# GpSimd's elementwise operations in a three-layer graph network: four of 256 columns in place of two of 512

## What was changed

The helper that all of GpSimd's wide operations go through issues one operation per tile of 256 columns. The columns, the values, the order of the operations and the waits stay; the semaphore is raised by the last of the four.

```diff
-            def in_halves(dst, a, b, op):
-                for g in range(G):
-                    half = slice(g * R, (g + 1) * R)
-                    v = pool.tensor_tensor(dst[:, half, :], a[:, half, :], b if b.shape[1] == R else b[:, half, :], op)
+            def by_tile(dst, a, b, op):
+                for t in range(T):
+                    v = pool.tensor_tensor(dst[:, t, :], a[:, t, :], b[:, 0, :] if b.shape[1] == R else b[:, t, :], op)
                 return v
...
-                in_halves(b, b, across(g1_row, layer(u)), ALU.mult).then_inc(s_hb1, 1)
+                by_tile(b, b, across(g1_row, layer(u)), ALU.mult).then_inc(s_hb1, 1)
```

More of the change, by code:

```diff
@@ L1594, in skip_shift @@
                 pool.wait_ge(s_hb1, u + 1)
-                in_halves(b, b, across(shift1_row, layer(u)), ALU.add).then_inc(s_hb, 1)
+                by_tile(b, b, across(shift1_row, layer(u)), ALU.add).then_inc(s_hb, 1)
             def new_x_scale(w):
                 pool.wait_ge(s_n2, w + 1)
-                in_halves(x_home(w), x_home(w), across(g2_row, layer(w)), ALU.mult).then_inc(s_xa1, 1)
+                by_tile(x_home(w), x_home(w), across(g2_row, layer(w)), ALU.mult).then_inc(s_xa1, 1)
             def new_x_shift(w):
                 pool.wait_ge(s_xa1, w + 1)
-                in_halves(x_home(w), x_home(w), across(beta2_row, layer(w)), ALU.add).then_inc(s_xa, 1)
+                by_tile(x_home(w), x_home(w), across(beta2_row, layer(w)), ALU.add).then_inc(s_xa, 1)
             def final_sum(v):
@@ L1607, in final_sum @@
                 pool.wait_ge(s_x0[v % 2], 16 * ((v - LAST0) // 2 + 1))
-                in_halves(stage[v % 2][:], x_home(v), stage[v % 2][:], ALU.add).then_inc(s_fin, 1)
+                by_tile(stage[v % 2][:], x_home(v), stage[v % 2][:], ALU.add).then_inc(s_fin, 1)
             def x_low(w):
                 pool.wait_ge(s_xhi, w + 1)
-                in_halves(x_lo[:], x_home(w), x_hi[:], ALU.subtract).then_inc(s_xlo, 1)
+                by_tile(x_lo[:], x_home(w), x_hi[:], ALU.subtract).then_inc(s_xlo, 1)
             def last_rstd(i, g, mean_var, step, rsq):
@@ L1723, in row_beside_x0 @@
                 pool.wait_ge(s_x0[v % 2], 16 * ((v - LAST0) // 2 + 1))
-                in_halves(stage[v % 2][:], stage[v % 2][:], across(beta2_row, L - 1), ALU.add).then_inc(s_xt, 1)
+                by_tile(stage[v % 2][:], stage[v % 2][:], across(beta2_row, L - 1), ALU.add).then_inc(s_xt, 1)
             def last_final_sum(v):
```

## The program it belongs to

```python
def _L0_gnn_ref(node_features, adjacency_matrix, attn_w, attn_b, W1, b1, W2, b2, g1, beta1, g2, beta2):
    ...
    for l in range(attn_w.shape[0]):                  # 3 layers
        si = x @ attn_w[l, :d]                        # x: (32, 256, 256)
        sj = x @ attn_w[l, d:]
        scores = si[:, :, None] + sj[:, None, :] + attn_b[l]
        scores = jnp.where(scores >= 0, scores, 0.2 * scores)
        scores = jnp.where(mask, scores, -jnp.inf)
        attn = jax.nn.softmax(scores, axis=-1)
        agg = jnp.einsum('bij,bjd->bid', attn, x)
        h = layernorm(x + agg, g1[l], beta1[l])
        ff = jax.nn.gelu(h @ W1[l] + b1[l], approximate=False) @ W2[l] + b2[l]
        x = layernorm(h + ff, g2[l], beta2[l])
    return x
...
x = _layernorm(x + _L0_gnn_ref(x, adj, ...), axis=-1)
```

## The kernel as it stood

| | before |
|---|---|
| median of 3 runs | 1207.38 us (1206.14 to 1207.42) |
| profiled execution | 1205.9 us, span 1203.8 us |
| PE busy | 1174.2 us (98%) |
| ACT busy | 1016.8 us (84%) |
| DVE busy | 1008.0 us (84%) |
| POOL busy | 858.0 us (71%), 880 instructions |
| 810 to 880 us (second layer) | POOL 51.15 of 70 us, DVE 58.34, PE 70.00 |
| 950 to 1020 us (last layer) | POOL 61.63 of 70 us, DVE 62.16, PE 70.00 |
| chain that ended last | PE 85%, DVE 6%, ACT 3%, POOL 2%, issue 2% |

### Its profile

One profiled execution on the slowest core, in us unless ns is written; L12 is line 12 of the kernel. 1 busy time (PEld: TensorE's weight loads), 2 busy tenths in 40 slices (PEclk: granted clock), 3 DMA queues, 4 the chain that ended last, 5 costly groups with the idle time before them and its releaser, 6 DMA issues.

```text
span 1203.8 us, 25139 instructions
## 1 busy us (share of the span) xinstructions
PE 1174.2 (98%) x8353; PEld 831.1 (69%) x8353; DVE 1008.0 (84%) x3328; ACT 1016.8 (84%) x1844; POOL 858.0 (71%) x880
## 2 busy tenths in 40 slices
PE   5999999999999999999999999999999999999995
PEld 4776777767777776776677677777676777676664
DVE  7899989998887888788788778887888888887656
ACT  4799998788888888888888888888999999999663
POOL 1646586886766676667666766676788989987877
PEclk9799999999999999999999999999999999999998
DMA  7976445244222223333223223323343455443422
GB/s 254 235 190 154 84 124 140 49 111 93 58 54 54 53 62 54 53 57 61 58 50 60 61 55 50 64 56 65 75 99 88 100 112 97 88 106 97 100 68 71
DMA packets 248749, 107.16 MB, mean 89 GB/s; under 512 B 204936, under 2 KB 240812, under 8 KB 248620
## 3 DMA queue, kind: packets, MB, share of 16 engines
q1 hardware_dynamic: 248620, 105.57, 39.1%
HBM read 42.62 MB, written 12.58 MB: 46 GB/s over the span
## 4 chain that ended last, share of the span: by engine, by line
PE 85%; DVE 6%; ACT 3%; POOL 2%; issue 2%; DMA 1%; SPq 1%; DVEq 0%; POOLq 0%; ACTq 0%
PE f_bank L503 37%; PE f_bank L491 37%; PE xb L478 10%; PE s_bank L464 1%; POOL x_store L1584 1%; DVE bs L1160 1%; DVE junk L1079 1%; DVE g_lo L1181 1%; DMA stage<-in_adj 1%; DVE mask L1090 1%; DMA nrm<-in_L_gnn_b 1%; DVE x_store L1192 1%; ACT g_hi L794 0%; ACT e L752 0%; DVE nrm L1151 0%
## 5 line engine op out<-in xcount | busy, mean ns | idle before, releaser
L503 PE MATMUL f_bank<-w_hi,g_hi 128*128 128x256 bf16 x1528 | 416.5, 273 | 0.7 <-DVE x_store L1187 0.2
L503 PE MATMUL f_bank<-w_hi,g_lo 128*128 128x256 bf16 x1528 | 416.5, 273 | 0.0
L503 PE MATMUL f_bank<-w_lo,g_hi 128*128 128x256 bf16 x1528 | 416.5, 273 | 0.0
L1181 DVE TENSOR_TENSOR g_lo<-f_bank,g_hi 128x512 bf16<-128x512 f32 x384 | 261.3, 682 | 87.5 <-ACT g_hi L794 86.6
L786 ACT ACTIVATE f_bank<-f_bank,cols 128x512 f32<-128x512 f32 x384 | 252.4, 657 | 89.6 <-PE f_bank L491 88.8
L491 PE MATMUL f_bank<-nt_hi,w_hi 128*128 128x512 f16 x768 | 291.4, 379 | 1.0 <-DVE g_lo L1181 0.7
L491 PE MATMUL f_bank<-nt_lo,w_hi 128*128 128x512 f16 x768 | 291.2, 379 | 0.0
L491 PE MATMUL f_bank<-nt_hi,w_lo 128*128 128x512 f16 x768 | 291.1, 379 | 0.0
L794 ACT ACTIVATE g_hi<-f_bank 128x512 bf16<-128x512 f32 x384 | 226.6, 593 | 53.1 <-PE f_bank L503 50.3
L1584 POOL TENSOR_TENSOR x_store<-x_store,g_row 128x512 f32<-128x512 f32 x94 | 154.0, 1659 | 118.0 <-DVE x_store L1192 118.0
L503 PEld LDWEIGHTS f_bank<-w_hi,g_hi 128*128 128x128 bf16 x1528 | 149.4, 98 | 55.8 <-issue 3.0
(11 more groups left out here) (86 smaller groups left out, 2037.5 us busy)
## 6 DMA issues: line engine op xcount, KB each, us to landing
x_store<-in_x SPq DMA_DIRECT2D x16, 512.0 KB, 4.9
stage<-in_adj SPq DMA_DIRECT2D x16, 512.0 KB, 4.8
mask<-mask_store SPq DMA_DIRECT2D x32, 256.0 KB, 2.8
stage<-in_x SPq DMA_DIRECT2D x16, 512.0 KB, 3.9
out<-stage SPq DMA_DIRECT2D x15, 512.0 KB, 3.2
x_store<-in_L_gnn_W SPq DMA_DIRECT2D x6, 1024.0 KB, 7.3
mask_store<-mask SPq DMA_DIRECT2D x16, 256.0 KB, 2.9
pt_hi<-p_hi SPq DMA_TRANSPOSE x48, 3.1
```

The costliest lines, as they stand in the source:

```text
L503: mm = pe.matmul(f2_bank[:, t, :], a[q % 3][:, t * P:(t + 1) * P], b[:, l, c, :], start=(c == 0 and i == 0 and t % 2 == 0), stop=(c == FC ...
L1181: dve.tensor_tensor(g_lo[q % 3][:], f1_bank[q % NB1][:], g_hi[q % 3][:], ALU.subtract)\
```

## Expected

The prediction took TensorE to set the time, with GpSimd's slack deciding any loss: 1207.4 + 10 (last layer) + 1.5 (start and end), rounded down to 1218 us, range 1208.5 to 1228.

## Timing with the edit

The kernel now needs 2.2% more time.

The changed kernel takes 1233.76 us (median of 4 runs, 1231.33 to 1234.14), the kernel before in the same rounds 1207.15 us: a ratio of 1.0221, 95% interval 1.021 to 1.0233, or 26.6 us more. The prediction was 1218 us with 1228 as the upper end: the side was right, the size too small.

The account below looks back on a forecast made before the run.

Parts of the forecast that it names:

- the cost of an instruction: GpSimd, every added instruction: about 0.15 us of fixed cost, from two independent 4-column operations starting 0.16 us apart.
- nothing moves in the steady steps before the last layer: First two layers: ten wide operations a step add about 1.5 us, which GpSimd's over 5 us idle absorbs.
- in the first two layers nothing should move: First two layers: about 1.5 us more a step against over 5 us idle on GpSimd (51 of 70 us busy).
- the last layer: Last layer: 1.8 us added a step, GpSimd 1.1 us behind in each of 14 steps, 15 us in all; +10 us.
- 5 us that buffers absorb: Last layer: GpSimd's lag reaches the GELU's low halves and then TensorE only after perhaps 5 us absorbed by buffers.
- The slack of 0.7 us: Last layer: of GpSimd's 2.27 us pause before the new x's gain, some 1.6 us can't shrink, about 0.7 us is slack.
- one loop was named: Last layer: GpSimd's only long pause, 2.27 us between reciprocal deviation and new x's gain, is mostly VectorE's normalisation.
- the end: Near start and end: wide operations stand on the chain itself; about ten more instructions there add 1.5 us together.

## Review

### Why the prediction had the side right and the size wrong

**The main cause.** The changed kernel took 1233.8 us, 26.6 more than before. Each added GpSimd instruction costs about 0.14 us of fixed time, and two parts of the kernel can't absorb it: in the last layer GpSimd's operations lie in loops with next to no slack, and in the first nine steps ScalarE and TensorE wait longer for results that GpSimd delays. With the split in the first, written-out part alone the kernel took 1217.1 us, with the split in the last layer and the end alone 1219.4 us, against 1206.4 us before: +10.7 and +13.0, together 23.7 of the 26.6 us. It is the count that costs, not the narrowness: with operations of 512 columns kept and one idle operation on 4 columns ahead of each, the same two parts lost 10.2 and 15.1 us. Of the 2.9 us left over, the traces show 2.6 at one place in the first part: there the changed kernel had a longer wait and a fall of TensorE's clock which the kernel with only the first part split, that issues the same instructions there, did not have. Whether every run of the changed kernel loses them is not shown.

**Right: the cost of an instruction.** The prediction took 0.15 us from two small operations that start 0.16 us apart. Four operations of 256 columns take 2.79 us where two of 512 took 2.50.

**Right: nothing moves in the steady steps before the last layer.** From unit 9 to unit 33 every step is 23.90 us, before and after; there GpSimd's pauses absorb ten more instructions.

**Wrong: "in the first two layers nothing should move".** This step failed, and with it the range, whose upper end was 1228 us: the sum had put the first two layers at nothing, but for a part of 1.5 us for start and end, and their first nine steps cost 10.7 us with the split there alone. The step took the idle time of a steady stretch of the second layer (51 of 70 us busy) for that of the first steps, where the order is another, written out by hand. By unit 8 the changed kernel was 13.7 us late in its trace. In those nine steps VectorE was 94% busy before (204.5 of 216.8 us), and GpSimd's idle quarter was made of waits for particular results, which a late instruction can't use. With the split ScalarE's waits for the statistics that GpSimd finishes rose from 4.6 to 12.8 us, and TensorE's waits for the GELU's low halves from 0.5 to 7.2 us. How much of the loss came by that way and how much by VectorE's 10.1 us of longer instructions wasn't separated; both follow from the added instructions, since with the wide operations whole and the idle small ones among them ScalarE waited 11.8 us, TensorE 6.3 us, and VectorE was busy for 215.1 us (204.5 before).

**Right in size, by two errors that cancel: the last layer.** The prediction let GpSimd fall behind by 1.1 us a step (1.8 us of added instructions less 0.7 us of slack) in 14 steps and took off 5 us that buffers absorb: +10. Measured were 1.27 us a step, in about eight steps, with hardly anything absorbed (the first step lost 0.45 us): 10.5 us up to unit 42. The slack of 0.7 us was right: the pause in which GpSimd waits for VectorE to normalise the new x went from 2.27 to 1.50 us and no lower. No run shows buffers that absorb 5 us. The 0.36 us more for the gain on the skip branch (3.15 us, with 2.79 for its like), a collision with VectorE's dot products, was not foreseen.

**Incomplete: one loop was named, and there were two.** The prediction saw the pause in which VectorE normalises. With that pause filled by another operation, the gain on the skip branch, the split of the last layer and the end still took 1217.7 us, with steps of 24.67 us: behind it stands VectorE's wait for the final sum, its 15.0 us of work in program order to the next normalisation, and GpSimd's gain, shift and final sum. With these three wide again and the other three split the kernel took 1206.7 us, no loss at all (ratio 1.0008, 0.9998 to 1.0018); with the other three wide again, as many instructions fewer, it took 1215.4 us.

**Too small: the end.** 1.5 us were given for about ten more instructions on the chain at the start and the end together; in the trace the end alone lost 3.5 us after unit 42.

### What to carry to other kernels

The price of splitting an operation was here the fixed cost of an instruction times the count, and it was paid only where a later result held up another engine: in the last layer, with the pause filled, six added instructions a step cost nothing on one set of operations and 9 us on another. Slack has to be read in each part of the program whose order differs, and in loops, from one wait through the engines back to it; an engine's idle share is no slack when its idle time is spent waiting for one particular result. Where a pause is filled and the step hardly falls, a second loop may stand right behind it, as it did here.

### What the runs showed of the hardware that was not expected

**Collisions of VectorE and GpSimd depend on which comes first.** VectorE's dot product reads two tensors from SBUF; it took 0.42 us in the last layer before and 0.94 us where GpSimd, by then a little late, was still at its gain on the skip branch. Two rows of VectorE's timeline, changed kernel (start, us, what):

```profile
1010.31 0.94 DVE L1079 SCALAR_TENSOR_TENSOR junk<-x_store,attn_row 128x256 f32<-128x256 f32 x1
...
1011.18 0.41 DVE L1079 SCALAR_TENSOR_TENSOR junk<-x_store,attn_row 128x256 f32<-128x256 f32 x1
```

The other way round GpSimd's small operations, 0.20 us alone, took 1.18 us where VectorE's 1.26 us subtraction for the low half of the attention weights had begun 0.14 us earlier; one of them did so in the kernel before as well (1.19 us). The Trainium skill says in "SBUF — State Buffer", section "Who interferes with whom", that a VectorE instruction with two SBUF inputs contends with a GpSimd instruction that reads SBUF, and that "Issue order, not op shape, decides who blocks." The traces agree: with 512 columns and idle small operations the same dot products averaged 605 ns, with 256 columns 597 ns, and the last rows below show one small operation at 1.19 us behind such a subtraction and at 0.20 us ahead of it.

**TensorE's clock fell once behind a short wait.** In the changed kernel TensorE waited 2.21 us for the GELU's low halves. Soon after it began again its granted clock fell to 0.50, the lower of its levels of 1.2 and 2.4 GHz, and from 150 to 155 us it was 0.66 in the mean (PE's timeline, then windows with the clock before the last two columns):

```profile
150.58 0.39 PE L491 MATMUL f_bank<-nt_hi,w_hi 128*128 128x512 f16 x1 [2.21 <-DVE g_lo L1181]
...
151.70 0.63 PE L491 MATMUL f_bank<-nt_lo,w_hi 128*128 128x512 f16 x1
...
150.00:155.00 5.00, 4.42 (x20) 2.61 (x21) 3.57 (x7) 4.94 (x10) 2.56 (x4) 0.66 0.29 95
...
152.00:153.00 1.00, 1.00 (x5) 0.47 (x4) 0.92 (x3) 0.97 (x2) 0.59 (x1) 0.50 0.00 0
```

With the split in the first part alone the wait at this place was 0.93 us and the clock stayed at 1.00. From there on the changed kernel is 2.6 us later than that one, which is most of the 2.9 us by which the whole change exceeds the sum of its two parts; 1.3 of the 2.6 are the longer wait, the other 1.3 arose while the clock was down. Both kernels issue the same instructions up to step 8. What parted them is a collision of the kind above: GpSimd's last small operation on the statistics, for which ScalarE waits, began just behind VectorE's subtraction in the changed kernel and just ahead of it in the other (two rows of each, changed kernel first):

```profile
145.26 1.21 DVE L1139 TENSOR_TENSOR p_lo<-e,p_hi 128x1024 f16<-128x1024 f32 x1
145.33 1.19 POOL L1576 TENSOR_TENSOR nmr<-nm,rs 128x4 f32<-128x4 f32 x1
```

```profile
145.03 0.20 POOL L1576 TENSOR_TENSOR nmr<-nm,rs 128x4 f32<-128x4 f32 x1
145.30 1.21 DVE L1139 TENSOR_TENSOR p_lo<-e,p_hi 128x1024 f16<-128x1024 f32 x1
```

ScalarE's normalisation then started at 146.56 us in place of 145.26, and TensorE's next product at 150.58 in place of 149.29. It is seen in one profiled execution of each; that it is so in all runs was not tried.
